# Two graph layers with expert FFNs on one core: the second layer's edge sums bunched at every second step, and its tiles cut smaller

## The chip, the cores and the metric

The kernel runs on one core of a Trainium2 chip. The metric is the device time of one execution in microseconds, lower is better. A chip core has five engines that run their own instruction streams and meet only at semaphores: PE (matrix multiply), DVE (vector), ACT (activation functions), POOL (here it only issues gathers from DRAM) and SP (here it only issues plain DMAs).

## What is computed

There are 6250 nodes with 256 features and 106,250 edges, sorted by their target node. Two layers follow each other, each made of a graph step and a mixture of eight experts with the best two of each token. Cut to what matters:

```python
x = x + gnn0(layernorm(x), edge_weight1, ...)   # mean of feat[src]*w over the edges of a node, then a linear map
x = x + ffn0(layernorm(x))                      # 8 experts 256 -> 512 -> 256, relu, two best of each token
x = x + gnn1(layernorm(x), edge_weight, ...)    # h = relu(x Wp); agg = segment_sum(w * h[src]**2) ** 0.5
                                                # out = h W1 + agg W2 + biases
x = x + ffn1(layernorm(x))                      # 8 experts 256 -> 256 -> 256, gelu, two best of each token
```

The graph step needs rows of other nodes, so the whole table of a layer must be in DRAM before its first edge is gathered. The FFN then works node by node.

## The kernel before, in words

**Tiles.** The 6250 nodes are 49 blocks of 128. A full tile is four blocks (512 nodes), a half tile two, and the last tile is one block. `ENDS` (line 25) says how each layer ends: both layers have eleven full tiles, two half tiles and one single, 14 in all. `Shape` (line 43) makes the sizes `T`, the starts `S`, and for each tile `END`: how many groups of edges must be summed before the tile may use its sums.

**Groups.** Edges go in 208 groups of 512 (`GE`). A full tile needs about 17 new groups, a half tile eight or nine. For each group POOL issues four indirect gathers (`gather_group`, the issue has line 593 in the profile), each of 128 rows, into a ring in SBUF. In the second layer the ring has eight places, and POOL waits for `group_summed` of the group eight places back before it overwrites one. DVE makes the one-hot matrices of the group (`onehots`, lines 1097 and 1098 in the second layer). PE multiplies the gathered rows with them into `psE` (`sum_groups`, line 676: four fp32 matmuls, eight records in the profile). DVE adds the 40 columns to the window `acc` (`add_windows`, line 1126).

**Steps.** The FFN of a tile is cut into `M` steps, 32 in the first layer and 16 in the second. In step `n` PE does in this order: `up` of step n+2 (line 686, six matmuls into `psH`), `down` of step n-1 (line 717, six matmuls into `psY`), every other step in the second layer a spread of the expert weights (line 693, `psC`), then the sums of the groups that are planned at this step. ACT applies the activation (`active`, line 1476) and makes the fp16 high part (line 1484). DVE scales by the expert weight (line 1287), makes the low part (line 1293), then in its step `n` adds the groups summed by PE at step n-1 and makes the one-hots of the groups of step n+1. `down` holds two waits for groups: before its fourth matmul it wants the one-hots of this step's groups, and before its sixth it wants every earlier group to have been added to the window:

```python
if d == 1 and m == 0 and gs:
    pe.wait_ge(l.onehot_ready, gs[-1] + 1)
if d == 1 and m == 2 and gs:
    pe.wait_ge(l.window_added, gs[0])
```

**The plan.** `plan` (line 355) spreads the groups of tile `t` evenly over places that `place` lists: for the second layer the steps 1 to 15 of tile t-2 and step 0 of tile t-1, each weighted by its tile's width plus 64. The result is `steps`, a list of groups for each step, which PE and DVE both read through `at`. With 17 groups for 16 places a full tile has a group in nearly every step, and a half tile in every second. The first tile's groups and most of the second tile's are summed ahead of the first FFN step.

**Other work of a tile.** Between the steps lies the preparation of the next tile: taking the window (DVE and a square root on ACT), the linear map (line 781), the layer norm, transposes (line 733), the gate (lines 795 and 803) and, two steps into a tile, the result of the tile before. Each of these is done once a tile, whatever its width.

**Queues.** SP issues the plain DMAs in program order. At the end of the first layer it waits until the last `down` has been done, issues the two loads of the second layer's expert weights (2 MB each, lines 550 and 551), and only then the results of the last tile: `x2` (line 513), `hT` (line 515) and `hp` (line 517). The last one completes the table that POOL gathers from in the second layer, and POOL waits for it (`s_hpw`) before its first gather.

Of the kernel before, what the change touches and what calls it, by code (L numbers as in the profile page):

```python
# [21 lines left out]
W = 40  # L22
SMALL = 13
LAG = 2
ENDS = (([], [2, 2, 1]), ([], [2, 2, 1]))
WACC = T + 256
HC0, HC1 = 4, 2
CP = 9
# [12 lines left out]
class Shape:  # L41


    def __init__(self, n, e, layer):
        blocks = -(-n // P)
        first, last = ENDS[layer]
        full = blocks - sum(first) - sum(last)
# [22 lines left out]
def build_program(nc, a, n_nodes, n_edges):  # L70
# [51 lines left out]
    with ctx:  # L122
# [143 lines left out]
        class Layer:  # L266
# [90 lines left out]
            def plan(self):  # L357


                steps = [[] for _ in range(self.M * self.NT + 2)]  # L360
                self.begun = [[] for _ in range(4)]
                for t in range(1, self.NT):
                    turns = self.place(t)
                    gs = list(self.groups(t))
                    whole = sum(w for w, _ in turns)
                    k, passed = 0, turns[0][0]
                    for i, g in enumerate(gs):
                        while passed * len(gs) <= (i + self.early) * whole and k < len(turns) - 1:
                            k += 1
                            passed += turns[k][0]  # L370
                        n = turns[k][1]
                        (self.begun[n] if t == 1 and k < 4 else steps[n]).append(g)
                self.steps = steps

            def place(self, t):
# [52 lines left out]
        def _(sp):  # L428
# [38 lines left out]
            def b2_load(l):  # L467

                for k in range(CP):
                    sp.dma_start(b2f[k * NX:(k + 1) * NX, :], a[("b2_0", "b2_1")[l.i]])\  # L470
                      .then_inc(l.b2_loaded, 16)
# [10 lines left out]
            def general_store(l):  # L482

                with sp.If(flag):
                    with sp.Fori(0, NF) as u:
                        sp.wait_ge(l.fb_tile, u + 1)
                        sp.dma_start(l.seed_d[:, :, bass.ds(u * T, T)],
                            acc[:, 0:l.parts, 0:T]).then_inc(l.fb_stored, 16)

            def seed_load(l, u):  # L490

                o, n = l.ST[u], l.TT[u]
                with sp.If(flag):
                    sp.wait_ge(l.seed_wanted, u + 1)
                    sp.dma_start(acc[:, 0:l.parts, 0:n], l.seed_d[:, :, o:o + n]).then_inc(l.seed_loaded, 16)

            def inputs(l, u):

                if l.i == 0:
                    wait(sp, l.featT_summed, 2 * u)  # L500
                    sp.dma_start(feat[:, 0:l.BT[u], :], rows(l, table0, u)).then_inc(l.feat_loaded, 16)
                    src = a["x"]
                else:
                    wait(sp, l.lin_summed, l.CB[u])
                    sp.dma_start(hTl[:, 0:l.TT[u]], hT_d[:, l.ST[u]:l.ST[u] + l.TT[u]]).then_inc(l.feat_loaded, 16)
                    src = x2_d
                wait(sp, l.res_ready, u)
                sp.dma_start(xin[:, 0:l.BT[u], :], rows(l, src, u)).then_inc(l.xin_loaded, 16)
# [21 lines left out]
            for l, results in ((L[0], results0), (L[1], results1)):  # L530
                if l.i == 1:
                    b2_load(l)
                    general_store(l)
                    sp.wait_ge(L[0].out_stored, 16 * L[0].NT)
                    sp.wait_ge(s_hTw, 16 * L[0].NT)
                inputs(l, 0)
                seed_load(l, 0)
                for t in range(l.NT):
                    last = t == l.NT - 1
                    if not last:  # L540
                        inputs(l, t + 1)
                    if l.i == 1 and not last:
                        seed_load(l, t + 1)
                    if t:
                        results(t - 1)
                    if l.i == 0 and not last:
                        seed_load(l, t + 1)
                if l.i == 0:
                    sp.wait_ge(l.hid_used, l.M * l.NT)
                    sp.dma_start(L[1].raw(0, NX), a["w1_1"]).then_inc(L[1].w1_loaded, 16)  # L550
                    sp.dma_start(L[1].raw(NX, NX), a["w2_1"]).then_inc(L[1].w2_loaded, 16)
                results(l.NT - 1)
            sp.wait_ge(L[1].out_stored, 16 * L[1].NT)
            sp.wait_ge(s_hpw, 16 * L[0].NT)

# [330 lines left out]
        def _(dve):  # L886
# [216 lines left out]
            def window_columns(l, g):  # L1103

                n = min(4, NG - g)
                _, vals = nc.values_load_multi_w_load_instructions(
                    base_i[l.i][0:1, g:g + n], engines=[mybir.EngineType.DVE], min_val=0, max_val=WACC - W,
                    skip_runtime_bounds_check_because="clamped to the range above")
                for k in range(n):
                    regs[g + k] = vals[k]  # L1110
# [548 lines left out]
```

## Time and profile before

| | |
|---|---|
| time, median of three runs | 3134.07 us (3125.82 to 3136.12) |
| profiled execution, its own time | 3126.67 us |
| its span from the first to the last instruction | 3124.8 us |
| PE matmul busy | 2351.4 us, 75% of the span |
| DVE, POOL, ACT busy | 1816.0, 1690.9 and 1136.3 us |
| first gather of the second layer | at 1758.51 us |
| second layer, tile 0, first activation | at 2001.70 us |

A row of a view gives the engine, the source line, the operation and the tiles as out<-in. "Idle before" names what ended the idle time of the engine. "remote" there means that a semaphore rose and the view found no instruction whose end fits it in time, and "issue" means that nothing that the profile shows was waited for. The clock granted to PE is given as a share of full speed, 2.4 GHz; its other level is half of that. In the stretches of the second layer used below, a stretch runs from the first activation (line 1476) of one tile to that of the next.

### The profile page before, as it was taken

Reading aid. Unit: us, or ns where it says so; the run is one execution under the profiler, and the core shown is the slowest. Engines: PE = TensorE matmul, PEld = TensorE weight load, DVE = VectorE, ACT = ScalarE, POOL = GpSimd, SP = SyncE. Lnnn points to the kernel's source line nnn. Section 1 sums busy time; section 2 is a strip of 40 time slices with the busy share of each in tenths; the row PEclk is TensorE's granted clock in tenths of the full one; section 3 lists DMA queues with packets and bytes.
Section 4 is the critical chain, followed back from the end, with each engine's and each line's share of the span. In section 5 each row is a group of like instructions: output and inputs, shape, how many; then the busy total and the mean of one; then the engine's idle time right before and its main releaser. Section 6 shows DMA issues by size and latency. Waiting matters only on the chain.

```text
span 3124.8 us, 44303 instructions
## 1 busy us (share of the span) xinstructions
PE 2351.4 (75%) x16325; PEld 1395.8 (45%) x16325; DVE 1816.0 (58%) x4532; ACT 1136.3 (36%) x1835; POOL 1690.9 (54%) x1678
## 2 busy tenths in 40 slices
PE   0136899989999999999999424577777676777897
PEld 0123444544544445445468324344444444444456
DVE  8454767667767667676676333344445444544566
ACT  3022344444443444433556201132233232323356
POOL 3666555564565565553330367666666666666620
PEclk9997999999999999999999655688888888888899
DMA  5532233332332333322220312122211222122210
GB/s 214 204 91 88 80 94 92 87 98 77 96 95 84 92 94 88 97 86 70 65 60 10 101 42 57 46 54 59 63 51 52 63 62 61 51 56 60 54 30 19
DMA packets 115778, 237.82 MB, mean 76 GB/s; under 512 B 30290, under 2 KB 69452, under 8 KB 115044
## 3 DMA queue, kind: packets, MB, share of 16 engines
q0 software_dynamic: 66560, 163.68, 19.1%
q1 hardware_dynamic: 48996, 71.26, 6.5%
q8 instruction: 129, 2.11, 0.3%
q14 instruction: 93, 0.76, 0.1%
HBM read 209.16 MB, written 25.67 MB: 75 GB/s over the span
## 4 chain that ended last, share of the span: by engine, by line
PE 41%; DVE 19%; another core or an unknown queue 18%; issue 16%; ACT 6%; DMA 1%; DVEq 0%; POOL 0%; ACTq 0%; SPq 0%; POOLq 0%
PE psH L686 14%; PE psY L717 13%; DVE hsc L1293 3%; PE psM L781 3%; DVE hid L1287 3%; PE psE L676 3%; ACT hid L1476 2%; PE psE L668 1%; PE psC L693 1%; ACT hsc L1484 1%; PE psM L733 1%; DVE acc L1126 1%; DVE acc L1145 1%; PE psM L741 1%
## 5 line engine op out<-in xcount | busy, mean ns | idle before, releaser
L593 POOL DMA_INDIRECT ring<-table,src_s x1664 | 1661.2, 998 | 1253.5 <-issue 611.7
L717 PE MATMUL psY<-hsc,wbuf 128*128 128x512 f16 (+2 forms) x4032 | 933.8, 362 | 275.3 <-DVE acc L1126 175.4
L686 PE MATMUL psH<-xnT,wbuf 128*128 128x512 f16 (+2 forms) x4032 | 936.2, 369 | 29.5 <-issue 18.5
L1476 ACT ACTIVATE hid<-psH,b,scl 128x512 f32<-128x512 f32 (+2 forms) x672 | 485.6, 723 | 1059.2 <-PE psH L686 482.2
L1287 DVE TENSOR_TENSOR hid<-hid,psC 128x512 f32<-128x512 f32 (+2 forms) x672 | 415.9, 619 | 601.8 <-ACT hid L1476 304.5
L717 PEld LDWEIGHTS psY<-hsc,wbuf 128*128 128x128 f16 x4032 | 386.3, 100 | 740.2 <-DVE acc L1126 214.3
L686 PEld LDWEIGHTS psH<-xnT,wbuf 128*128 128x128 f16 x4032 | 383.6, 104 | 364.6 <-issue 91.5
L1293 DVE TENSOR_TENSOR hsc<-hid,hsc 128x512 f16<-128x512 f32 (+2 forms) x672 | 415.7, 619 | 0.3 <-ACT hsc L1484 0.3
L1484 ACT ACTIVATE hsc<-hid 128x512 f16<-128x512 f32 (+2 forms) x672 | 381.3, 567 | 37.3 <-DVE hid L1287 35.7
L1126 DVE TENSOR_TENSOR acc<-acc,psE 128x120 f32 (+1 forms) x416 | 98.5, 237 | 324.4 <-remote 265.5
L676 PEld LDWEIGHTS psE<-ohbuf,ring 128*128 128x128 f32 x1664 | 260.3, 229 | 44.0 <-DMA ring<-table,src_s 20.7
L676 PE MATMUL psE<-ohbuf,ring 128*128 128x40 f32 x1664 | 249.9, 308 | 20.5 <-DMA ring<-table,src_s 20.5
L643 PE MATMUL psY<-ones_h 128*128 128x1 f16 x92 | 15.8, 186 | 258.7 <-DVE ohbuf L1093 110.3
L668 PE MATMUL psE<-ohbuf,ring 128*128 128x80 f16 x1664 | 140.8, 203 | 26.8 <-DMA ring<-table,src_s 26.0
L1124 DVE TENSOR_TENSOR acc<-acc,psE 128x80 f32 x208 | 49.1, 236 | 176.6 <-remote 117.1
L668 PEld LDWEIGHTS psE<-ohbuf,ring 128*128 128x128 f16 x1664 | 125.3, 103 | 43.7 <-DMA ring<-table,src_s 26.3
L670 PE MATMUL psE<-ohbuf,ring 128*128 128x40 f16 x1664 | 137.5, 189 | 1.7 <-issue 1.7
L670 PEld LDWEIGHTS psE<-ohbuf,ring 128*128 128x128 f16 x1664 | 118.7, 98 | 25.9 <-issue 7.7
L643 PEld LDWEIGHTS psY<-ones_h 128*128 128x128 f16 x92 | 11.5, 127 | 265.8 <-DVE ohbuf L1093 111.4
L1489 ACT ACTIVATE wbuf<-wbuf,scl 128x1024 f16<-128x1024 f32 (+1 forms) x32 | 29.9, 935 | 250.9 <-issue 118.4
L1093 DVE TENSOR_TENSOR ohbuf<-ohbuf,wpair 128x320 f16<-128x320 f16 x208 | 102.4, 492 | 7.1
L693 PE MATMUL psC<-cT,spread 128*128 128x512 bf16 (+2 forms) x224 | 84.7, 378 | 19.9 <-DVE hid L1287 19.9
(161 smaller groups left out, 1907.4 us busy)
## 6 DMA issues: line engine op xcount, KB each, us to landing
ring<-table,src_s POOLq DMA_INDIRECT x1664
wbuf<-w_in SPq DMA_DIRECT2D x2, 4096.0 KB, 25.9
wbuf<-x_in SPq DMA_DIRECT2D x7, 896.0 KB, 12.2
table<-ring SPq DMA_DIRECT2D x7, 896.0 KB, 3.6
feat<-table SPq DMA_DIRECT2D x11, 512.0 KB
xin<-x_in SPq DMA_DIRECT2D x11, 512.0 KB
x_d<-x SPq DMA_DIRECT2D x11, 512.0 KB
xin<-x_d SPq DMA_DIRECT2D x11, 512.0 KB
```

The source lines that it names most:

```text
L593: pool.indirect_dma_start(out=l.ring[:, g % l.R, k, :], out_offset=None, in_=l.table, in_offset=bass.IndirectOffsetOnAxis(ap=src_s[:, c:c ...
L668: mm(psE[:, u:u + 2 * W], hi, ohw0[:, q, k, :, :].rearrange("p c n -> p (c n)"), start=(k == 0), stop=False)
L670: mm(psE[:, u:u + W], lo, ohw0[:, q, k, 0, :], start=False, stop=(k == SUB - 1))
L676: last = mm(psE[:, o:o + W], l.ring[:, r, k, :], ohw1[:, q, k, :], start=(k == 0), stop=(k == SUB - 1))
L686: last = mm(psH[n % 2][:, 0:l.TT[t]], l.w1(e, i, k, c), x[:, j, k, 0:l.TT[t]], start=(k == 0 and m == 0), stop=(k == KD - 1 and m == 2))
L693: mm(psC[:, 0:l.TT[t]], spread[:, e, :], cT[t % 2][:, 0:l.TT[t]], start=True, stop=True)\
L717: last = mm(psY[d][:, 0:l.TT[t]], l.w2(e, i, c, d), h[:, j, 0:l.TT[t]], start=False, stop=(n == l.M - 1 and m == 2))
L1126: tt_(v, v, ps, ALU.add).then_inc(l.window_added, 1)
L1287: tt_(h, h, psC[:, 0:l.TT[t]], ALU.mult).then_inc(l.hid_scaled, 1)
L1293: tt_(h[:, 1, 0:l.TT[t]], hid[n % 4][:, 0:l.TT[t]], h[:, 0, 0:l.TT[t]], ALU.subtract).then_inc(l.hid_lo, 1)
L1476: f(hid[n % 4][:, 0:l.TT[t]], psH[n % 2][:, 0:l.TT[t]], (ACT.Relu, ACT.Gelu)[l.i], scale=l.un_up, bias=l.b1[:, n // l.HC, n % l.HC:n % l.H ...
L1484: f(hsc[k % HS][:, 0, 0:l.TT[t]], hid[n % 4][:, 0:l.TT[t]], ACT.Copy).then_inc(l.hid_hi, 1)
```

## The change

There are three edits. The second layer's end is now eight half tiles and a single, so that it has eight full tiles, eight half tiles and one single, 17 instead of 14. In the second layer `plan` moves the groups of each odd step to the even step behind it, so that two or three are summed together in a full tile; in a half tile, with eight or nine groups for 16 places, it mostly moves one group by one step. And at the end of the first layer SP issues the results of the last tile ahead of the wait and the two weight loads.

```diff
-ENDS = (([], [2, 2, 1]), ([], [2, 2, 1]))
+ENDS = (([], [2, 2, 1]), ([], [2] * 8 + [1]))
...
                         (self.begun[n] if t == 1 and k < 4 else steps[n]).append(g)
+                if self.i == 1:
+                    for k in range(1, len(steps) - 1, 2):
+                        steps[k + 1], steps[k] = steps[k] + steps[k + 1], []
                 self.steps = steps
...
                         seed_load(l, t + 1)
+                results(l.NT - 1)
                 if l.i == 0:
                     sp.wait_ge(l.hid_used, l.M * l.NT)
                     sp.dma_start(L[1].raw(0, NX), a["w1_1"]).then_inc(L[1].w1_loaded, 16)
                     sp.dma_start(L[1].raw(NX, NX), a["w2_1"]).then_inc(L[1].w2_loaded, 16)
-                results(l.NT - 1)
```

## Rows read from the trace of the kernel before

**Rows 1.** The page: POOL's busy tenths in 40 slices; one kind of store.
```profile
POOL 3666555564565565553330367666666666666620
...
table<-ring SPq DMA_DIRECT2D x7, 896.0 KB, 3.6
```

**Rows 2.** Windows, whole tiles: stretch, length; busy (instructions) by engine; PEclk, DMA share, GB/s.
```profile
765.20:887.60 122.40, 112.18 (x844) 59.47 (x843) 85.01 (x194) 51.04 (x81) 68.12 (x69) 1.00 0.31 91
2001.70:2095.40 93.70, 74.91 (x368) 43.23 (x369) 47.46 (x126) 30.62 (x43) 62.88 (x64) 0.81 0.20 54
2600.50:2701.30 100.80, 70.71 (x398) 42.69 (x398) 49.39 (x131) 32.40 (x48) 67.28 (x68) 0.89 0.21 58
2904.60:2982.40 77.80, 63.65 (x353) 36.86 (x351) 43.68 (x110) 32.33 (x47) 47.12 (x46) 0.93 0.19 52
2982.40:3036.50 54.10, 53.16 (x302) 30.12 (x301) 36.77 (x97) 31.43 (x47) 13.98 (x15) 1.00 0.14 36
3036.50:3073.40 36.90, 31.09 (x263) 24.96 (x262) 24.60 (x80) 24.63 (x47) 0.00 (x0) 1.00 0.06 21
```

**Rows 3.** Lines, shapes apart, 2100 to 2904 us: count, busy us, mean ns, idle before.
```profile
L593 POOL DMA_INDIRECT ring<-table,src_s x538 | 532.9, 990 | 272.7 <-issue 152.4 <-remote 106.1 <-PE psE L676 14.2
...
L1098 DVE TENSOR_TENSOR ohbuf<-ohbuf,w_s 128x160 f32<-128x160 f32 x135 | 44.0, 326 | 4.6
L1097 DVE TENSOR_TENSOR ohbuf<-iota,drel 128x160 f32<-128x160 f32 x135 | 43.1, 319 | 0.0
...
L1126 DVE TENSOR_TENSOR acc<-acc,psE 128x40 f32 x135 | 26.2, 194 | 129.2 <-remote 114.6 <-PE psE L676 8.8 <-issue 2.9
```

**Rows 4.** Timeline around one stall: start, length, instruction [idle before <- releaser].
```profile
2436.30 0.98 PE L676 MATMUL psE<-ohbuf,ring 128*128 128x40 f32 x8
...
2447.69 0.94 POOL L593 DMA_INDIRECT ring<-table,src_s  x1 [0.30 <-issue]
2451.65 0.78 ACT L1476 ACTIVATE hid<-psH,b,scl 128x512 f32<-128x512 f32 x1 [5.89 <-remote]
2451.67 0.20 DVE L1126 TENSOR_TENSOR acc<-acc,psE 128x40 f32 x1 [5.10 <-remote]
...
2451.93 0.61 PE L717 MATMUL psY<-hsc,wbuf 128*128 128x512 f16 x1 [12.27 <-DVE acc L1126]
2452.29 0.99 POOL L593 DMA_INDIRECT ring<-table,src_s  x1 [3.65 <-remote]
```

**Rows 5.** Waits from 2100 to 2904 us: who for whom; total us, times, longest.
```profile
ACT hid L1476 <- remote: 173.8, 40, 9.3
...
PE psY L717 <- DVE acc L1126: 138.9, 36, 12.3
DVE acc L1126 <- remote: 114.6, 40, 8.5
POOL ring L593 <- remote: 106.1, 40, 4.2
```

**Rows 6.** SP and POOL at the border of the layers.
```profile
1742.33 0.34 SPq L550 DMA_DIRECT2D wbuf<-w_in  x1
...
1749.00 0.32 SPq L517 DMA_DIRECT2D table<-hp  x1
...
1758.51 0.94 POOL L593 DMA_INDIRECT ring<-table,src_s  x1 [144.19 <-issue]
```

**Rows 7.** Groups of sums on PE (line 676, eight records a group) in three stretches.
```profile
2904.60:2982.40 77.80, 11.72 (x88) 12.46 (x88) 0.93 0.19 52
2982.40:3036.50 54.10, 7.85 (x64) 8.32 (x64) 1.00 0.14 36
3036.50:3073.40 36.90, 2.95 (x24) 2.92 (x24) 1.00 0.06 21
```

**Rows 8.** Waits of PE in the stretch 2904.6 to 2982.4 us.
```profile
PE psC L693 <- DVE hid L1287: 5.2, 2, 4.2
...
PE psY L717 <- DVE acc L1126: 4.0, 1, 4.0
```

## The prediction, made before the change was run

> **What bounds the kernel now.** I read the page first, then windows cut at the tiles of the second layer, then the waits inside them, then one stall in the timeline. The page shows POOL busy at six tenths or more from the second layer's start almost to the end [rows 1]; nothing there says that it is the limit. The windows show more. A full tile in the middle takes 100.8 us, PE is busy for 70.7 of them at a granted clock of 0.89, and POOL issues 68 gathers, four for each of 17 groups [rows 2]. POOL's own floor is lower: a gather takes 0.990 us [rows 3] and the gap behind it, when nothing is waited for, 0.30 us [rows 4], so 68 cost 87.7 us. So neither PE nor POOL is full, and something couples them.
>
> The same full tile takes 54.1 us where only 15 gathers are issued in it, at clock 1.00, and 77.8 us where 46 are [rows 2]. The waits say where the time lies: from 2100 to 2904 us, eight tiles, PE sat idle for 138.9 us inside `down` until DVE had added the last group to the window, 17.4 us a tile; DVE's add itself waited 114.6 us for something "remote", and so did ACT (173.8) and POOL (106.1) [rows 5]. The stall in the timeline tells what that is. PE starts the sum of a group at 2436.30 and is through with it 0.98 us later. DVE's add of it, an activation of ACT and POOL's next gather, which all wait for semaphores of PE, start at 2451.67, 2451.65 and 2452.29, after POOL's last gather had started at 2447.69 [rows 4]. PE's signals come many microseconds late, and come together, when the gathers pause. So I read the second layer as a chain PE, DVE, PE that is stretched by late signals while gathers run.
>
> **The change part by part.** The sum goes against the span, 3124.8 us. The profiled execution took 3126.67 us, 7.4 below the median of the runs, 3134.07; I scale at the end by 3134.07/3126.67.
>
> *SP's order.* The store of `hp`, which POOL waits for, is issued at 1749.00, behind 4 MB of weights issued from 1742.33 on, and the first gather comes at 1758.51, 9.5 us later [rows 6]. Stores of 896 KB landed in 3.6 us where less was ahead of them [rows 1]. So 9.5 - 3.6 = 6 us go; the bounds are 0 and 9.5. The weights are issued about 7 us later; in all 19 groups are summed ahead of the first tile, so they are hidden, and if not, they cost those 7 us.
>
> *Bunching, tiles 0 to 5.* These six tiles stay full and each has 17 groups to sum; they now take 2600.5 - 2001.7 = 598.8 us [rows 2]. PE does not wait for groups in odd steps any more, and in an even step it wants groups that it summed two steps before, so DVE has a step more for the add. At most the 17.4 us go, but POOL's floor of 87.7 allows only 13. From the other side: the late signals stay, and other waits stand behind this one. The nearest row is tile 9 with 11 groups in 16 steps [rows 7]: PE's wait for the window is only 4.0 us there, but a wait for the scaled hidden tile has come up, 5.2 us [rows 8]. I take half, 8.7 us a tile, 52 us in six. The bounds are 76 us less, or more than now: DVE makes up to three one-hots and adds in one step, two more than today at 0.319 + 0.326 + 0.194 us each [rows 3], 1.7 us; if PE stood for all of it in each of eight even steps, 13 us a tile, 81 in six. PE's sums stay the same in number; only their place changes.
>
> *Tiles 6 and 7* remain full, but sum the groups of half tiles, 17 in both. They correspond to the old tiles 9 and 10, 77.8 + 54.1 = 131.9 us, with 88/8 = 11 and 8 groups [rows 7] and 61 gathers [rows 2]. Two groups fewer at 0.98 us, and 68 gathers. What a gather costs the chain follows from those two tiles: 77.8 - 54.1 = 23.7 us, less 3 groups at 0.98, over 46 - 15 = 31 gathers, 0.67 us each. (Check: 54.1 + 9 x 0.98 + 53 x 0.67 = 98.4 for a tile with 17 groups and 68 gathers; measured 100.8.) So 131.9 - 2 + 7 x 0.67 = 134.6, 2.7 us more.
>
> *Tiles 8 to 13* are six half tiles with gathers running, in place of three full ones, old tiles 6 to 8, 2904.6 - 2600.5 = 304.1 us [rows 2]. No row shows a half tile under gathers. Without any, one with three groups took 36.9 us [rows 2, 7]; 5.5 groups more make 42.3. Its 34 gathers need 43.9 us of POOL. From above: 34 x 0.67 = 22.8 us on top, 65.1. From below: in the first layer a tile also has one group in every second step, with 69 gathers in 122.4 us, and PE is busy in 112.2 of them [rows 2], so lateness costs it only a factor of 1.09 there; that makes 46.2. Between the two I take 55 us: the cadence is that of the first layer, but a step is shorter, so less lies beside a late signal. Six make 330, 26 more than the 304.1.
>
> *Tiles 14 to 16* stand for the old 11 to 13, the same sizes with the same few groups: 88.3 us from 3036.5 to the end [rows 2], no change.
>
> Sum: -6 - 52 + 2.7 + 26 = -29 us, so 3097 for the profiled execution and 3104 on the scale of the median.
>
> **A rule weighed.** The granted clock is 0.81 to 0.89 in tiles with waits in them and 1.00 in the half tile without gathers [rows 2]. The Trainium skill (TensorE: Matmul & The Clock Gate, section "HAM oscillation — how this bites in real kernels") says that a loop whose bursts of matmuls are short beside the waits between them keeps falling to half clock. Here that speaks against the half tiles. It is the last rival below.
>
> **The rivals.**
>
> 1. *POOL becomes the bound.* The window wait goes for good and nothing takes its place: full tiles run at 87.7 us (72.6 less in six) and half tiles at 46.2 (26.9 less). With SP's 6 and the 2.7 that is -103: 3031. For it: the floor lies close below. Against it: while POOL issues without a pause, signals came latest [rows 4], and it would then never pause.
>
> 2. *Half tiles pay in full for late signals*, which is the case on the other side. Place: tiles 8 to 13. Price: 0.67 us for each gather, however short the steps, 65.1 us a half tile, 86.5 more than the three full tiles; and with the same cause left in the full ones only half of my 52 us goes. -6 - 26 + 2.7 + 86.5 = +57: 3191. For it: tile 9, where groups were sparse and the lateness stayed. Against it: the first layer. It decides from a half tile of 60 us on, where my own sum reaches zero.
>
> 3. *The waits only change their names.* A full tile stays at 100.8, a half tile takes half of that, 50.4: -6 + 2.7 - 2 = -5: 3129. For it: the price per gather explains a full tile without the window wait (98.4). In this case bunching does not do what it is there for.
>
> 4. *The clock.* Half tiles with gathers stay at the half clock of 1.2 GHz. PE's busy 31.1 + 5.4 us [rows 2, 7] would double to 73, 18 above my 55, 108 in six: 3213. Against it: the clock in tile 9 was 0.93.
>
> **How the numbers follow.** My forecast has 0.40, the rivals 0.20, 0.20, 0.14 and 0.06. The predicted time is the forecast's, 3104; its own range is 3075 to 3130 (full tiles 89 to 95 us, half tiles 52 to 59). A measurement of this kernel can tell about 0.3%, 9 us, from no change. Faster: nearly all of the forecast, the first rival and a little of the third, 0.58. Within 0.3%: 0.15, most of the third rival and the forecast's edge. Slower: 0.27. The range that leaves out two in ten reaches over most of rivals 1 and 2, 3020 to 3180; the bunch's worst bound, 81 us, lies inside its upper end together with my 55 us half tiles.
>
> **What would show it.** In the changed profile: the first gather at about 1752.5; full tiles of about 92 us with the wait of line 717 for the window below 9 us a tile; half tiles of about 55 us at tiles 8 to 13, the number that decides; tiles 14 to 16 at 88 us. Wrong would be half tiles above 60 us, or full tiles that stay at 100 with their idle time now ahead of lines 686, 693 or 676. If PE's idle time went to waits for gathered rows, POOL would be the bound, and the first rival right.

## The result, and the profile after

The changed kernel takes 3169.27 us (median of ten runs, 3158.17 to 3179.29) against 3126.79 us for the kernel before (ten runs beside them). The ratio is 1.0131, with a 95% interval from 1.0106 to 1.0157 (the quotient of these two medians is 1.0136). It is slower by 1.3%, and I had forecast faster.

The profiled execution of the changed kernel took 3148.26 us, 21 us under its median and 10 us under the fastest of the ten; one more execution, not among the ten either, took 3190.58 us. The profiled one's span is 21.7 us longer than that of before (3146.5 against 3124.8), so the two traces show about half of what the medians show; where a size matters, the experiments below give it with an interval.

The windows of the changed kernel, cut as before at the first activation of a tile, show where the time went. The columns are those of [rows 2]; the stretches are tiles 0 to 5, 6 and 7, 8 to 13 (half tiles under gathers), and 14 to the end.

```profile
1984.20:2601.20 617.00, 470.90 (x2337) 276.39 (x2338) 293.93 (x776) 191.90 (x274) 389.68 (x398) 0.81 0.21 55
2601.20:2742.80 141.60, 120.28 (x656) 67.96 (x655) 81.52 (x209) 63.38 (x93) 84.17 (x87) 0.94 0.20 54
2742.80:3058.40 315.60, 244.70 (x1798) 192.71 (x1797) 170.25 (x578) 145.21 (x277) 176.97 (x184) 0.86 0.20 53
3058.40:3146.50 88.10, 70.50 (x703) 59.61 (x700) 52.29 (x182) 59.63 (x129) 0.00 (x0) 0.97 0.04 14
```

| part | before, us | after, us | moved by | forecast |
|---|---|---|---|---|
| start of the span to tile 0 of the second layer | 2001.7 | 1984.2 | -17.5 | -6 |
| full tiles 0 to 5 | 598.8 | 617.0 | +18.2 | -52 |
| tiles 6 and 7 | 131.9 | 141.6 | +9.7 | +2.7 |
| six half tiles for three full ones | 304.1 | 315.6 | +11.5 | +26 |
| tiles 14 to 16 | 88.3 | 88.1 | -0.2 | 0 |

The sum is 21.7 us, the difference of the spans. The bunched full tiles, the part that was to bring the gain, became longer. Of the first part's 17.5 us, 10.8 had been gained by the first gather (the border of the layers is shown below). The other 6.7 lie between it and tile 0, a stretch of 243.2 us before; in kernels with the old order it takes from 231 to 248 us, so no edit can be named for them.

The waits between 2082.4 and 2601.2 us (five full tiles; who for whom, total us, times, longest) show that the change did what it says.

```profile
ACT hid L1479 <- PE psH L689: 115.9, 34, 10.2
ACT hid L1479 <- remote: 112.4, 15, 14.9
...
DVE hid L1290 <- ACT hid L1479: 84.4, 31, 8.7
POOL ring L596 <- PE psE L679: 71.9, 21, 8.5
...
PE psC L696 <- DVE hid L1290: 37.8, 10, 12.8
...
POOL ring L596 <- remote: 32.4, 20, 3.8
...
PE psY L720 <- ACT cT L1472: 24.6, 4, 7.6
DVE lg L1225 <- remote: 24.5, 5, 11.9
DVE acc L1129 <- remote: 23.3, 13, 4.7
...
ACT hid L1479 <- issue: 8.1, 3, 4.0
```

Two lines of the kernel before, from 2100 to 2904 us, belong beside them.

```profile
ACT hid L1476 <- PE psH L686: 102.9, 35, 7.5
...
ACT hid L1476 <- issue: 70.6, 18, 7.6
```

PE's wait for the window, 138.9 us in eight tiles before [rows 5], is gone from these waits. In its place PE waits for DVE's scaling ahead of a spread (37.8 us, up to 12.8 at once, line 696). ACT's idle time before its activations, mostly for PE's `up`, is 115.9 + 112.4 + 8.1 us in five tiles, 47 us a tile, where it was 173.8 [rows 5] + 102.9 + 70.6 us in eight, 43 a tile. The longest of ACT's waits for something "remote" was 9.3 us before [rows 5] and is 14.9 now. POOL's waits for a slot of the ring, under both names, are 71.9 + 32.4 us, 20.9 a tile; before they were 106.1 + 14.2 us in eight tiles [rows 3], 15.0 a tile.

One stall of the changed kernel in the timeline (start, length, instruction, idle before and its releaser) shows what such a wait looks like.

```profile
2211.31 2.77 PE L679 MATMUL psE<-ohbuf,ring 128*128 128x40 f32 x24
...
2218.23 1.46 PE L689 MATMUL psH<-xnT,wbuf 128*128 128x512 f16 x6
...
2221.26 0.39 PE L696 MATMUL psC<-cT,spread 128*128 128x512 bf16 x1 [0.28 <-issue]
...
2231.03 0.78 ACT L1479 ACTIVATE hid<-psH,b,scl 128x512 f32<-128x512 f32 x1 [10.03 <-remote]
2231.66 0.94 POOL L596 DMA_INDIRECT ring<-table,src_s  x1 [0.30 <-issue]
...
2235.39 0.69 DVE L1290 TENSOR_TENSOR hid<-hid,psC 128x512 f32<-128x512 f32 x1 [8.43 <-remote]
...
2236.09 1.40 POOL L596 DMA_INDIRECT ring<-table,src_s  x1 [3.49 <-remote]
```

At 2211.31 PE sums three groups in one go (24 records) and so frees three slots of the ring. The gathers then run on to 2232.6. PE ends an `up` at 2219.69, but ACT starts on it at 2231.03, 11.3 us later. The spread ends at 2221.65, and DVE's scaling, which needs it and that activation (done at 2231.81), starts at 2235.39. POOL starts again 0.7 us after that, behind a pause of 3.49 us. The ends of PE's matmuls are modelled in the profile, so the delays are only as sure as that.

At the border of the layers SP's order does what I expected of it (start, length, instruction):

```profile
1743.61 0.32 SPq L520 DMA_DIRECT2D table<-hp  x1
1743.97 1.56 SPq L554 DMA_DIRECT2D wbuf<-w_in  x1
...
1747.69 0.94 POOL L596 DMA_INDIRECT ring<-table,src_s  x1 [138.80 <-issue]
```

From the issue of the last `hp` store to the first gather 4.08 us pass, against 9.51 before [rows 6], which is 5.43 us less. The store itself is issued 5.39 us earlier because the first layer ended that much earlier in this execution (its last activation at 1734.88 us instead of 1740.28), which is no work of the change.

### The profile page after: what moved, and what is told of

Read it like the earlier page. It is cut to its first block, busy times and chain, and to the rows that moved or that the text cites. A ratio compares the mean times of both kernels' runs of the same rounds, so it can differ in the third digit from the quotient of the medians.

```text
span 3146.5 us, 46004 instructions
## 1 busy us (share of the span) xinstructions
PE 2400.2 (76%) x16931; PEld 1472.8 (47%) x16931; DVE 1840.3 (58%) x4721; ACT 1182.4 (38%) x1973; POOL 1676.6 (53%) x1678
## 4 chain that ended last, share of the span: by engine, by line
PE 49%; DVE 17%; issue 16%; another core or an unknown queue 12%; ACT 5%; DMA 1%; DVEq 0%; POOL 0%; ACTq 0%; SPq 0%; POOLq 0%
PE psH L689 17%; PE psY L720 16%; PE psE L679 4%; PE psM L784 4%; DVE hid L1290 3%; DVE hsc L1296 2%; PE psE L671 1%; ACT hid L1479 1%; PE psC L696 1%; PE psM L736 1%; ACT hsc L1487 1%; DVE acc L1129 1%; DVE ohbuf L1101 1%; DVE wbuf L1037 1%
## 5 line engine op out<-in xcount | busy, mean ns | idle before, releaser
L720 PE MATMUL psY<-hsc,wbuf 128*128 128x512 f16 (+2 forms) x4320 | 947.6, 352 | 132.0 <-issue 45.5
L689 PE MATMUL psH<-xnT,wbuf 128*128 128x512 f16 (+2 forms) x4320 | 956.3, 358 | 37.1 <-issue 24.7
L1479 ACT ACTIVATE hid<-psH,b,scl 128x512 f32<-128x512 f32 (+2 forms) x720 | 502.4, 698 | 1099.1 <-PE psH L689 568.5
L1290 DVE TENSOR_TENSOR hid<-hid,psC 128x512 f32<-128x512 f32 (+2 forms) x720 | 422.9, 587 | 644.9 <-ACT hid L1479 335.2
L720 PEld LDWEIGHTS psY<-hsc,wbuf 128*128 128x128 f16 x4320 | 418.0, 101 | 558.5 <-issue 121.4
L689 PEld LDWEIGHTS psH<-xnT,wbuf 128*128 128x128 f16 x4320 | 415.3, 104 | 372.6 <-issue 106.1
L1296 DVE TENSOR_TENSOR hsc<-hid,hsc 128x512 f16<-128x512 f32 (+2 forms) x720 | 423.3, 588 | 0.4 <-ACT hsc L1487 0.3
L1487 ACT ACTIVATE hsc<-hid 128x512 f16<-128x512 f32 (+2 forms) x720 | 390.6, 542 | 46.2 <-DVE hid L1290 37.8
L679 PE MATMUL psE<-ohbuf,ring 128*128 128x40 f32 x1664 | 261.2, 318 | 49.6 <-issue 34.6
L696 PE MATMUL psC<-cT,spread 128*128 128x512 bf16 (+2 forms) x248 | 88.7, 358 | 102.9 <-DVE hid L1290 69.1
L646 PEld LDWEIGHTS psY<-ones_h 128*128 128x128 f16 x92 | 11.3, 125 | 265.3 <-DVE ohbuf L1096 124.7
L1096 DVE TENSOR_TENSOR ohbuf<-ohbuf,wpair 128x320 f16<-128x320 f16 x208 | 102.3, 492 | 7.1
```

The costliest lines, as they stand in the source:

```text
L679: last = mm(psE[:, o:o + W], l.ring[:, r, k, :], ohw1[:, q, k, :], start=(k == 0), stop=(k == SUB - 1))
L689: last = mm(psH[n % 2][:, 0:l.TT[t]], l.w1(e, i, k, c), x[:, j, k, 0:l.TT[t]], start=(k == 0 and m == 0), stop=(k == KD - 1 and m == 2))
L720: last = mm(psY[d][:, 0:l.TT[t]], l.w2(e, i, c, d), h[:, j, 0:l.TT[t]], start=False, stop=(n == l.M - 1 and m == 2))
L1290: tt_(h, h, psC[:, 0:l.TT[t]], ALU.mult).then_inc(l.hid_scaled, 1)
L1296: tt_(h[:, 1, 0:l.TT[t]], hid[n % 4][:, 0:l.TT[t]], h[:, 0, 0:l.TT[t]], ALU.subtract).then_inc(l.hid_lo, 1)
L1479: f(hid[n % 4][:, 0:l.TT[t]], psH[n % 2][:, 0:l.TT[t]], (ACT.Relu, ACT.Gelu)[l.i], scale=l.un_up, bias=l.b1[:, n // l.HC, n % l.HC:n % l.H ...
```

## The experiments

The runs of before beside each set are its measure: their medians lay between 3125.9 and 3165.9 us from set to set, so only ratios are compared. Line numbers shift by a few from kernel to kernel. Where a full tile's length is given, it is the mean of tiles 1 to 8 (1 to 5 in kernels with eight full tiles).

### The three edits one by one

**SP's order alone.** The diff is the last hunk of the change.

> SP's order alone, all else as before. The changed kernel's first gather came at 1747.7 us against 1758.5 before, and its first full tile of the second layer at 1984.2 against 2001.7. Theory A (the late signals of PE set the full tiles, the border is independent of them): the 11 to 17 us are SP's own, so 11 to 17 us faster, some 0.35 to 0.55%. Rival B (the border's gain is given back, because the gathers run ahead to a full ring of eight groups either way and the rest of the layer waits for them): the first tile starts earlier, the end does not, within 5 us of before.

Measured: 0.9989 (0.9969 to 1.0009). From the store of `hp` to the first gather it takes 3.6 us:

```profile
1766.58 0.32 SPq L517 DMA_DIRECT2D table<-hp  x1
...
1770.20 0.95 POOL L593 DMA_INDIRECT ring<-table,src_s  x1 [138.70 <-issue]
```

So some 6 us are gained at the border, as in the changed kernel. Theory A's 11 to 17 us, read from the earlier first tile, are outside the interval; rival B's 5 us hold for the median. Whether the 6 us (0.2%) reach the end is inside it: this can't be told.

**Bunching alone.** The diff is the hunk in `plan`.

> The bunched sums alone, in the nine full tiles and in all smaller ones, SP's order and the tiles as before. Theory A: the window wait goes, other waits for PE's late signals come up, and a full tile costs what the first six cost in the changed kernel, 102.9 us against 99.8: some 27 us slower over nine tiles, 0 to 40. Rival C (bunching gains what I forecast, 8.7 us a tile, and it is the half tiles behind that take it back by changing when gathers run): 50 to 80 us faster.

Measured: 1.0162 (1.0138 to 1.0186), 51 us slower. The nine full tiles take 976.0 us here, and 920.5 us in the kernel with SP's order alone, which ran beside it (one window each, bunched first).

```profile
2024.70:3000.70 976.00, 721.19 (x3484) 428.27 (x3528) 442.43 (x1163) 287.65 (x412) 592.98 (x610) 0.80 0.19 53
```

```profile
2008.30:2928.80 920.50, 682.85 (x3493) 399.18 (x3536) 437.26 (x1168) 289.25 (x411) 600.62 (x608) 0.84 0.20 56
```

That is 6.2 us a tile and 55.5 us in nine, as much as the whole loss, so the loss lies in the full tiles. It is larger than theory A's 27 us (0 to 40). My forecast's mechanism (rival C) is out: no half tile behind it was needed to turn a gain into a loss.

**Half tiles alone.** The diff is the line `ENDS`.

> Eight full and eight half tiles alone, without bunching and with SP's order of before. Theory A: half tiles 8 to 13 cost 52.6 us each in the changed kernel against 304.1 for the three full tiles of before, and tiles 6 and 7 9.7 more: 15 to 25 us slower. Rival D (half tiles are dear only when their sums are bunched): 10 us slower at most.

Measured: 1.0018 (1.0005 to 1.0031), some 6 us slower. Rival D's bound of 10 us holds; theory A's 15 to 25 us do not. Tiles 8 to 13 take 311.1 us here.

### What the gathers have to do with it

**The changed kernel with a quarter of the gathers.**

```diff
-                for k in range(SUB):
+                for k in range(SUB if l.i == 0 else 1):
...
-                            last = mm(psE[:, o:o + W], l.ring[:, r, k, :], ohw1[:, q, k, :],
+                            last = mm(psE[:, o:o + W], l.ring[:, r, 0, :], ohw1[:, q, k, :],
```

> The changed kernel with one of the four gathers of each group in the second layer; PE sums the rows of that one four times, so three quarters of the edges are left out there and PE's and DVE's work stays the same. Theory A (late signals come from the gathers): full tiles fall from 102.9 to about 75 to 80 us and PE's waits for late signals go nearly entirely. Rival E (PE's signals are late because of PE's own bunched work, or DVE and ACT are the limit): full tiles stay above 92 us.

**The kernel before with a quarter of the gathers**, by the same edit.

> The kernel before with one of the four gathers of each group in the second layer (PE sums its rows four times; three quarters of the edges are left out there). The changed kernel thinned in the same way had full tiles of 67.1 us. Theory F (bunching costs only through the gathers: it frees ring slots two or three at a time, the gathers run in longer bunches, and a signal of PE is held for the whole of a bunch): full tiles of 65 to 70 us here, as with bunching. Rival G (the bunch of one-hots, adds and sums in one step is what costs): full tiles here are shorter by most of the 6 us that bunching cost with all gathers, 59 to 63 us.

Measured: one window of a full tile of each, first bunched, then not.

```profile
2021.20:2088.30 67.10, 64.33 (x394) 40.60 (x398) 48.69 (x130) 32.34 (x46) 16.93 (x17) 1.00 0.13 37
```

```profile
2018.10:2084.20 66.10, 64.17 (x394) 40.60 (x398) 48.18 (x131) 32.38 (x46) 18.57 (x17) 1.00 0.13 38
```

PE and DVE do the same work as with all gathers, in two thirds of the time, at clock 1.00. Bunched tiles are 1.0 us longer than others, against 6.2 us with all gathers: theory F's 65 to 70 us hold, rival G's 59 to 63 do not. Of the guesses for the changed kernel thinned, theory A had the way right but not the size (75 to 80 us; it is 67.1), and rival E's 92 us and more is out. The waits of the kernel before, thinned, in eight full tiles:

```profile
POOL ring L593 <- PE psE L676: 376.6, 127, 4.4
...
DVE hid L1287 <- remote: 32.3, 24, 1.4
...
PE psY L717 <- DVE acc L1126: 9.3, 16, 1.0
```

The wait that the change was to remove is 9.3 us where it was 138.9 [rows 5], with not one sum moved. And no wait for a "remote" release is longer than 1.4 us there. In the changed kernel thinned the longest is 3.7 us, in five full tiles:

```profile
DVE hid L1290 <- remote: 18.5, 10, 3.7
```

I also counted, over the second layer, the activations that start more than 1 us after both the end of their `up` and ACT's instruction before: 51 with 199 us in the kernel before, none in both thinned kernels. In the kernel before each of tiles 0 to 9 has three or more of them, and tiles 10 to 13, with 15 gathers or none, have none. PE's signals are late while all the gathers run, and were not late with few.

**Pairs and fours.** The sums stay one at a step; the gathers of two (four) groups wait until two (four) slots are free.

```diff
-                    pool.wait_ge(l.group_summed, g - l.R + 1)
+                    after = g if l.i == 0 else min(g // 2 * 2 + 1, NG - 1)
+                    pool.wait_ge(l.group_summed, after - l.R + 1)
```

> The kernel before, its sums one at each step, but in the second layer the gathers go in pairs of groups: both wait until two slots of the ring are free. Theory F: most of the loss of bunching without any bunched sum, full tiles of 104 to 109 us against 101 to 102, ratio 1.008 to 1.02. Rival G: no change, ratio 0.997 to 1.003. Rival H: fewer pauses, so faster, full tiles of 98 us.

> As the pairs, but in fours: a bunch of 16 gathers takes about 20.6 us. Theory F: a signal can be held for up to 20 us, worse than pairs: full tiles of 110 to 125 us, ratio 1.02 to 1.06. Rival G: no change. Rival H: faster than pairs.

Measured: pairs 1.0124 (1.0072 to 1.0176), fours 1.0521 (1.0492 to 1.0550). Theory F holds in both, G and H fall. Holding the gathers back until two slots are free brings a loss like that of bunching, without one bunched sum.

**Bunched sums, spaced gathers.** The diff adds to the bunching:

```diff
+                self.where = {g: (k, j) for k, gs in enumerate(steps) for j, g in enumerate(gs)}
...
+                    k, j = l.where.get(g - l.R, (0, 0))
+                    if l.i == 1 and j > 0:
+                        pool.wait_ge(l.hid_used, k + 1)
+                        hold(pool)
```

> Bunched sums as in e2, but the gathers that a bunch frees are spaced: those of its second and third group also wait until PE is through with the next step. Theory F: the bunch of gathers is what costs, so full tiles fall from 108.4 to 101 us or less, ratio 1.00 or below. Rival G: unchanged, about 108, ratio 1.016. Rival H (every pause of the gathers has a price of about 2.5 us, so more pauses are worse): 110 us and more.

Measured: 1.0010 (0.9990 to 1.0030), full tiles of 103.4 us against 108.6 for bunching alone. The sums are bunched as before and the loss is gone, but no gain comes either: theory F's ratio holds within the interval, its 101 us a tile do not. Rivals G and H are out.

POOL's row in the lines view (count, busy us, mean ns, idle before by releaser) tells these kernels apart. Each is over eight full tiles; for the kernel before it stands in [rows 3]. SP's order alone:

```profile
L593 POOL DMA_INDIRECT ring<-table,src_s x542 | 535.6, 988 | 286.2 <-issue 158.2 <-remote 109.6 <-PE psE L676 18.4
```

Bunching alone:

```profile
L596 POOL DMA_INDIRECT ring<-table,src_s x544 | 530.1, 974 | 338.0 <-issue 150.7 <-PE psE L679 147.9 <-remote 39.4
```

Pairs:

```profile
L594 POOL DMA_INDIRECT ring<-table,src_s x544 | 533.2, 980 | 337.8 <-issue 156.3 <-PE psE L677 127.1 <-remote 54.5
```

Fours:

```profile
L594 POOL DMA_INDIRECT ring<-table,src_s x544 | 532.4, 979 | 416.2 <-PE psE L677 239.6 <-issue 158.8 <-remote 17.7
```

Bunched sums with spaced gathers:

```profile
L601 POOL DMA_INDIRECT ring<-table,src_s x548 | 539.2, 984 | 288.4 <-issue 155.3 <-remote 93.7 <-PE psY L725 21.3
```

Read them as two parts: what the gathers themselves take (busy and "issue"), and the rest of the idle time, in which POOL waits for a free slot. For SP's order alone these are (535.6 + 158.2)/8 = 86.7 us and (286.2 - 158.2)/8 = 16.0 us a tile.

| a full tile, us | length | gathers themselves | POOL waits |
|---|---|---|---|
| before (804 us over 8) [rows 3] | 100.5 | 85.7 | 15.0 |
| SP's order alone | 103.0 | 86.7 | 16.0 |
| bunched sums, spaced gathers | 103.4 | 86.8 | 16.6 |
| bunched sums | 108.6 | 85.1 | 23.4 |
| gathers in pairs | 108.6 | 86.2 | 22.7 |
| gathers in fours | 118.7 | 86.4 | 32.2 |

The first two rows do the same work in these tiles, so 2.5 us between two traces mean nothing. The first part is the same in all, within 1.7 us. A full tile is as long as its gathers, plus the time POOL stands still for a slot; bunching adds 7 us to the second. That the two parts make up the length is only bookkeeping; that the first does not move, and the second goes with the number of slots that are waited for at once, is what the runs show.

The pauses grow more than the runs of gathers between them. Counted over eight full tiles, with a pause of over 0.6 us as the end of a run, a run has on average 10.8 gathers in the kernel before, 9.5 with SP's order alone, 12.1 with bunched sums, 11.1 in pairs and 14.7 in fours. A pause lasts 2.5, 2.5, 4.1, 3.8 and 7.1 us.

PE's clock does not explain the loss, as the windows of the eight tiles show, first for bunched sums with spaced gathers, then for pairs:

```profile
2122.50:2949.90 827.40, 653.92 (x3159) 377.73 (x3200) 394.82 (x1040) 257.13 (x370) 539.23 (x548) 0.81 0.20 57
```

```profile
2115.10:2984.00 868.90, 611.26 (x3156) 364.70 (x3198) 391.94 (x1042) 259.02 (x369) 533.11 (x544) 0.82 0.18 54
```

The granted clock is nearly the same, 0.81 and 0.82. The kernel in which PE is busy for longer (653.92 us) has no loss, and the one with 611.26 us has it.

**Quarter gathers, as many as before.**

```diff
+                    p = P if l.i == 0 or g < l.R else 32
-                        out=l.ring[:, g % l.R, k, :], out_offset=None, in_=l.table,
...
+                        out=l.ring[0:p, g % l.R, k, :], out_offset=None, in_=l.table,
...
```

> The kernel before with as many gathers as before in the second layer, each of 32 rows instead of 128 but for those of the first eight groups (the other rows are left from earlier, so three quarters of the edges are left out). If the hold goes by the gathers' count: full tiles near 100 us, POOL's gathers still 0.9 us or more. If it goes by the time POOL is busy or by rows: full tiles between 66 (the thinned kernel) and 80 us, with a gather below 0.6 us.

Measured: full tiles of 103.5 us, the whole kernel 3142.63 us in one run, beside 3125.92 us for the kernel before.

```profile
L594 POOL DMA_INDIRECT ring<-table,src_s x548 | 499.0, 911 | 325.7 <-issue 155.0 <-remote 128.1 <-PE psE L677 42.6
```

A gather of 32 rows takes 0.911 us of POOL, one of 128 rows 0.990 [rows 3]. The traffic falls from 58 GB/s in a full tile before [rows 2] to 24 in this kernel's full tiles, and nothing is gained; activations are late as before, 56 with 221 us, counted as above. So it is the number of gathers that counts, or the time POOL works on them, which this run can't part, but not their bytes. The Trainium skill (DMA: Bandwidth & Descriptors, section "Anatomy of one DMA — SWDGE (gpsimd) path") says that making descriptors costs little and that many can be emitted before the added cost shows. The small step from 0.911 to 0.990 us agrees.

**Breaking up the bunches that form by themselves.** In the kernel before, runs of some 11 gathers form by themselves, as counted above.

```diff
+                self.where = {g: k + j for k, gs in enumerate(steps) for j, g in enumerate(gs)}
...
+                    k = l.where.get(g - l.R, -1)
+                    if l.i == 1 and k >= 0:
+                        pool.wait_ge(l.hid_lo, min(k + 2, l.M * l.NT))
```

> The kernel before, sums one at each step, and in the second layer each group's gathers also wait until DVE has finished the step after the one whose sum freed the slot, so that bunches of gathers that form by themselves (10.9 gathers in the mean) are broken up. Theory F, continued below one group: pauses per tile fall below 15 us, full tiles of 95 to 100 us, ratio 0.98 to 0.995. Rival H (each pause has a price of about 2.5 us, so 12 to 17 pauses are dearer than the hold that they save): full tiles of 108 us and more, ratio 1.015 and more.

Measured: 1.0105 (1.0075 to 1.0134). Neither theory's number: full tiles of 105.2 us. The kernel doesn't do what it was made for, since its runs hold 10.6 gathers on average. It only added a wait:

```profile
L597 POOL DMA_INDIRECT ring<-table,src_s x543 | 530.5, 977 | 308.6 <-issue 159.9 <-DVE hsc L1297 87.6 <-remote 59.3
```

Whether runs shorter than those of before would bring something is still open.

### What is left of the change without its loss

**The changed kernel without bunching.**

> The changed kernel without its bunched sums: SP's order and the half tiles are kept. Theory F (bunching is the whole loss, the two other edits are worth about nothing): ratio 0.9989 x 1.0018 = 1.0007, between 0.997 and 1.004. Rival I (the edits work on each other, since after came out 0.4% better than the product of the three alone): 0.993 or less.

Measured: 0.9989 (0.9973 to 1.0005). Bunching is the whole loss; theory F holds, rival I is out. By tiles, in the order of the first table:

```profile
1988.50:2597.90 609.40, 456.94 (x2349) 268.89 (x2347) 291.18 (x773) 192.36 (x274) 404.26 (x407) 0.83 0.21 57
2597.90:2734.60 136.70, 124.39 (x655) 69.48 (x656) 81.24 (x207) 63.89 (x94) 79.17 (x80) 0.92 0.19 53
2734.60:3039.30 304.70, 234.57 (x1801) 191.73 (x1800) 170.80 (x579) 144.95 (x276) 178.55 (x184) 0.88 0.20 54
```

A half tile under gathers takes 50.8 us, half of a full one: six of them 304.7 us (311.1 with half tiles alone), where three full tiles took 304.1 before.

**The changed kernel with spaced gathers.** The diff is that of the spaced kernel above.

> The changed kernel whole, with the gathers that a bunch frees spaced as in e6. Theory F: the loss of 1.3% goes but no gain comes, ratio 0.997 to 1.004. Rival I: 0.993 or less, since without the window wait the half tiles are shorter. Rival J (spacing helps full tiles only): 1.006 or more.

Measured: 1.0051 (1.0030 to 1.0071), between theory F's 1.004 and rival J's 1.006; rival I is out. Full tiles are as long as without bunching (102.3 us; 102.2 in the kernel without bunching), tiles 8 to 13 are not: 316.6 us against 304.7.

**Bunching in the half tiles only**, in even steps (shown) and then in odd ones, and the changed kernel thinned without bunching.

```diff
-                    for k in range(1, len(steps) - 1, 2):
+                    for k in range(8 * self.M + 1, len(steps) - 1, 2):
                         steps[k + 1], steps[k] = steps[k] + steps[k + 1], []
```

> The changed kernel with bunched sums in the half tiles only; the eight full tiles sum one group at a step. The parts add up if the half tiles lose 11 us of 3126 here, ratio 0.9989 + 0.0035 = 1.0024, between 1.000 and 1.005, with half tiles 8 to 13 at 52 to 53 us against 50.8 without bunching. If the half tiles' loss came from the full tiles' bunching before them (rings and lead upset): ratio 0.997 to 1.000 and half tiles at 51 us.

> As e14 (bunching in the half tiles only), but the groups of each pair of steps go to the odd step, the earlier one. Rival K (the even step, with its spread of the gate's weights, is the wrong place): no loss, 0.997 to 1.000, half tiles of 50 to 51 us. Theory F (the bunch itself): as e14, 1.001 to 1.004, 52 to 53 us.

> The changed kernel without bunching and with one of four gathers of each group in the second layer (PE sums its rows four times; three quarters of the edges are left out there). Bunched and thinned, half tiles 8 to 13 took 40.3 us each. Theory F (only held signals cost): 39.5 to 40.5 here too. Rival G, for half tiles alone (the bunch's own work in a short step costs): 37 to 39 us, so that most of the 2 us a half tile that bunching costs with all gathers is there without them.

Measured: even steps 1.0023 (1.0004 to 1.0042), tiles 8 to 13 in 316.5 us; odd steps 1.0018 (0.9998 to 1.0038), 319.7 us. Thinned, the six take 238.7 us without bunching and 242.1 with it, 0.6 us a tile. So in half tiles, too, bunching costs with all gathers (2 us a tile against the 304.7 us, 1 against the 311.1) more than without; the step's parity is not the reason, and rival K is out here. The parts add up: the changed kernel lost 10.9 us in tiles 8 to 13 (315.6 against 304.7), 0.35% of the whole, and with 0.9989 that makes 1.0024. Why spacing gives nothing back there is not settled. With 8.5 groups in eight even steps few groups of a half tile are together at all, so spacing has little to hold apart.

**Bunching in odd steps, all tiles as before.**

```diff
+                if self.i == 1:
+                    for k in range(1, len(steps) - 1, 2):
+                        steps[k], steps[k + 1] = steps[k] + steps[k + 1], []
```

> As e2 (bunching alone, tiles as before), but in odd steps. Theory F: full tiles of 106 to 110 us again, ratio 1.012 to 1.02. Rival K: 1.005 or less.

Measured: 1.0071 (1.0048 to 1.0095), full tiles of 105.4 us; neither theory's number, though 106 us was near. The bunch costs in odd steps too, but less than half of what it costs in even ones (1.0162). POOL's row says the same:

```profile
L596 POOL DMA_INDIRECT ring<-table,src_s x542 | 528.1, 974 | 318.4 <-issue 149.8 <-PE psE L679 114.6 <-remote 53.9
```

It waits (318.4 - 149.8)/8 = 21.1 us a tile, between 16.0 and 23.4. So the place has a share in the loss of the full tiles. That it is the spread in the even step that adds it was only argued: PE's longest waits in the changed kernel stand there (12.8 us, line 696). Another reason was not tested: bunching in even steps sums half of the groups a step later, in odd steps a step earlier. Being later does not cost by itself, as the kernel with spaced gathers sums at the same steps without a loss.

No version that does all the sums ran faster than the kernel before beyond its interval.

## Why the prediction was wrong, point by point

- **SP's order, -6 us.** Right at its place: 5.4 us in the changed kernel, 5.9 in the run alone. In the time of the whole it is too small to be seen. I counted 19 groups ahead of tile 0; the trace of before has 35 (280 records of line 676 from 1758 to 2001.7 us). The later weights cost nothing that shows: tile 0 came 17.5 us earlier.
- **Bunching, -52 us in six full tiles.** Wrong, and this is the step that failed and turned the sign: +18.2 us in the trace, and 6.2 us a tile in the run alone, 37 in six. I priced the window wait as if it held the tile (at most 17.4 us go, half taken). The runs show it to be PE's share of a common standstill: with a quarter of the gathers it falls from 138.9 to 9.3 us without any bunching, and with bunching it goes and the tile gets longer. The tile lasts as long as its gathers, 85 to 87 us, and POOL's waits for a slot, 16 us without bunching and 23 with it. The sign that I had named for being wrong came: full tiles of some 103 us, with idle time ahead of line 693 (696 now). I had the gathers' floor, 87.7 us, in the sum, but only as a limit to the gain, and I called POOL not full. What I said of PE's sums, that they "stay the same in number; only their place changes", hid the cost: their place decides when slots come free, and so how long POOL stands still.
- **The nearest row was the wrong one.** Tile 9 had little wait for the window [rows 8], but it also had few gathers. It could not tell late signals under sparse gathers from late signals under bunches. [Rows 4] pointed the other way: signals came when the gathers paused. I used that to read the chain and against the first rival, but gave it no price in the bunch.
- **The bounds** of the bunch, 76 us less to 81 more, held the result. The lower one is 72.6 by the sum that the first rival uses. The upper one stood on DVE's work in one step, and that is not the price: with a quarter of the gathers the same work costs 1.0 us a tile.
- **Tiles 6 and 7, +2.7 us:** +9.7 with bunching and 136.7 - 131.9 = +4.8 without. That the second is near 2.7 is luck. Without bunching 19 groups (152 records of its line 676) and 80 gathers ran there, where I had counted on 17 and 68. That is as many groups as before and 19 more gathers, by my own price 12.7 us more. So the counts were too low and 0.67 us for a gather too much, and the two errors met.
- **Half tiles, 55 us each:** 52.6 with bunching and 50.8 without. The 55, a guess between 46.2 and 65.1, was 2.4 us too high for what was run, and rival 3's 50.4 fits the unbunched ones. The point that was to decide, 60 us, was not reached, and yet the kernel is slower: rival 2 comes near in time (3191) with the wrong mechanism, which is luck.
- **Tiles 14 to 16, no change:** 88.1 against 88.3 us.
- **Rival 3, the waits change their names,** is the nearest in mechanism, with 0.14. That PE's wait would change its name was right (line 696 in place of 717), but its price, nothing in the full tiles, was not.
- **Rival 4, the clock:** the half tiles ran at a granted clock of 0.86, which excludes 1.2 GHz throughout. Full tiles are granted 0.80 to 0.89 in the windows with all gathers ([rows 2] and those above) and 1.00 with a quarter of them, where PE is busy for 64.2 us of 66.1. The Trainium skill (TensorE: Matmul & The Clock Gate, section "HAM oscillation — how this bites in real kernels") has the clock fall again and again in a loop whose bursts of matmuls are short beside its waits. The trace agrees in part: the mean is lower where PE waits, so between its two levels the clock did fall for a share of the time, but it stood at full speed for more than half of it.

The forecast of the time, 3104, missed by 2.1%; the range, 3020 to 3180, held it, but by the width that the rivals gave it and not by my sum, which had the full tiles going the other way.

## What to carry to other kernels

A wait that ends last on PE is worth its length only if nothing else sets the pace of the tile. Before pricing its removal, add up each engine over the stretch: here POOL's gathers with their gaps were 86 us of 101, and the rest was POOL's wait for ring slots, which no run here shortened. When work that frees a buffer is moved or grouped, ask what the freed buffer starts and in what lumps: the same sums, grouped, cost 1.6%, and nothing that could be measured once their gathers were spaced (tiles as before, 1.0010).

## What the runs showed of the hardware

PE's signals reach the other engines late while POOL issues indirect gathers: 11.3 us in the stall shown, up to 14.9 in one wait of ACT, and no activation late by over 1 us with a quarter of the gathers (the longest "remote" wait of DVE is 1.4 us there, 3.7 with bunching). Bytes are not the cause: a quarter of the rows in as many gathers left the tile (103.5 us) and the late activations (221 us) as they were. What holds the signals is not shown.

How much of a full tile's loss is held signals, and how much is POOL merely standing still because slots come in lumps, stays open. Late activations, counted as above, came to 271 us in the second layer with bunched sums, 289 in pairs and 314 in fours, against 140 with SP's order alone and 199 in the kernel before, which has the same full tiles; but also to 227 us with spaced gathers, where the tile was not longer. POOL's wait goes with the tile's length in all rows of the table; the lateness of single signals does not.
